# Attentions 1 and 2 of a fused transformer chain: score products on four row tiles at a time, and another sequence for attention 2

## The chip, the cores and the metric

One core of a Trainium2 chip runs the whole program in one launch. The metric is the device time of one execution in microseconds (us), from runs of the kernel; smaller is better. The kernel before took 1576.42 us (median of three runs, 1574.07 to 1576.71).

## The reference, cut to what matters

Four layers follow one another on x (16 batches, 100 rows, 256 features) and a context (16 batches, 361 rows, 256 features). Layer 0 has a causal self-attention with 16 heads of 16 features, a cross-attention to the context with the same heads, and a feed-forward part, each with a residual and a normalisation. Layers 1 to 3 (self- and cross-attention with 4 heads, gated feed-forward parts, a scan over 100 steps beside an 8-head cross-attention, a last attention to the context) are not touched by the change. What the change touches is this, twice, with `causal=True` and keys from x, then with `causal=False` and keys from the context:

```python
s = jnp.einsum('bhqe,bhke->bhqk', q, k) * (1.0 / math.sqrt(D_MODEL))
if causal:
    s = jnp.where(mask, s, -jnp.inf)
w = jax.nn.softmax(s, axis=-1)
o = jnp.einsum('bhqk,bhke->bhqe', w, v)
```

## The kernel before, in words

The activations are kept transposed (features on the 128 partitions, two chunks of 128 features), four batches of 100 rows side by side (a group, 400 columns). The program is a list per engine, written in the same order for TensorE (PE), ScalarE (ACT), VectorE (DVE) and GpSimd (POOL), with counting semaphores between them. Attention 1 is called `s0` in the code and attention 2 `c0`. Each has 16 batches, and each batch b is a row of small pieces whose order stands in `ORDER` (line 144):

- `T0..T7`: scores of batch b+1 in bf16, only to find the largest score of each query (`pe_tops`, line 503). A top is two matmuls, on two 32-row tiles of the array (a head pair needs 32 rows) and into two PSUM banks; DVE takes the maxima of both (line 1476). In `s0` there are two tops of eight score matmuls, each begun by two matmuls that add the causal mask (line 515).
- `X`: the maxima are transposed by PE (`pe_turn`, line 535), and DVE makes rows of them (line 1487).
- `R0..R5`: the scores of b with keys on the partitions, in fp32 (`pe_scores`, line 538). A round is two matmuls that subtract the maxima (line 557) and four fp32 products (eight matmuls in the trace, line 561), on two row tiles and into two banks; ACT then takes the exponential (line 1136). `s0` has two rounds.
- `V0..V2` and `K0`, `K1`: values of b+1 and keys of b+2 (lines 439 and 489), moved out of PSUM by ACT (lines 1107, 1086, 1090).
- `p0` and `P1` (in `s0` `P0` and `P1`): products of the exponentials with the values (line 600), for feature chunk 0 of b in this batch and for chunk 1 of b-1 in the next. Then `n0` and `n1`: ACT and DVE divide by the sums (lines 1118 to 1521).
- `F`: one slot for work of the groups beside this one: the output products (`y`, two), mean and variance of the normalisation, and the queries of the next group (`q`, two). `POST_AT` and `PRE_AT` say in which slot of a group the outputs and the queries begin. With 3 slots a batch, a group of `c0` has 12 slots, and six hold a product of PE.

PSUM has eight banks. A `Ring` hands them out in turn, and PE waits before a use until the work that last read the bank is done. `wide["c0"]` gives pairs (0,1), (2,3), (4,5) to tops, rounds and keys; `lin["c0"]` is bank 6 alone, for V, F and X; `held` is bank 7, for the sums of `p0` and `P1`. In `s0`, `wide` has two pairs and `lin` three banks. A batch of `c0` takes 15 pairs from its ring (8 tops, 6 rounds, 1 for both keys), so each piece has the same pair in every batch.

Of the kernel before, what the change touches and what calls it, by code (L numbers as in the profile page):

```python
# [16 lines left out]
DC = D // P  # L17
# [101 lines left out]
for a in ATT.values():  # L119
# [23 lines left out]

ORDER = {
# [5 lines left out]
}  # L150
POST_AT = {"s0": 3, "c0": 0, "s1": 2, "c1": 0, "c2": 6}
PRE_AT = {"s0": 11, "c0": 4, "s1": 4, "c1": 3, "c2": 1}
NORM_OF = {"s0": "n1", "c0": "n2"}
AFTER = {"f0": "c0", "f1": "s1", "f2": "c1"}
FINAL = ("c2", B - 1)
# [44 lines left out]
def build(nc, book, x_in, ctx_in, vec_in, const_in, src_in, w0_in, w1_in, w2_in, tw_in, out, spill):  # L200
    known = book.known
    with ExitStack() as ctx:
# [98 lines left out]
        def mark(track, point, by=1):  # L301

            counts[track] += by
            book.marks[point] = (track, counts[track])
            book.totals[track] = counts[track]
            return by
# [39 lines left out]
                book.banks[use] = b  # L346
                return b

        lin = {"s0": Ring([4, 5, 6]), "c0": Ring([6]), "s1": Ring([4, 5, 6]), "c1": Ring([4, 5, 6]), "c2": Ring([4, 6]), "c2 fill": Ring([6]), "": Ring([6, 7])}
        wide = {"s0": Ring([0, 2], 2), "c0": Ring([0, 2, 4], 2), "s1": Ring([0, 2], 2), "c1": Ring([0, 2], 2), "c2": Ring([0, 2], 2)}  # L350
        held = Ring([7])
        flow = Ring([0, 1, 2, 3, 4, 5])
# [36 lines left out]
        def queries_of(t, b, i, c):  # L389
            if ATT[t]["e"] == 2:  # L390
                return QM[tile_rows(t, i), masks_slot(t, b), c, :, :]
            return QO[tile_rows(t, i), q_slot(t, b // GB), c, b % GB * S:(b % GB + 1) * S]
# [110 lines left out]
        def pe_tops(pe, t, b, j):  # L503

            a = ATT[t]
            if due(f"{t} qh{b}"):
                pe.wait_ge(pool_results, at(f"{t} qh{b}"))
            i0, of = a["tops"][j]
            if a["self"]:
                if due(f"{t} kh{b // GB} 1"):  # L510
                    pe.wait_ge(act_results, at(f"{t} kh{b // GB} 1"))
                bk = wide[t].take(pe, f"{t} s{b} {j}", (f"{t} m{b} {j}",) * 2)
                if a["causal"]:
                    for d in range(2):
                        nc.tensor.matmul(PS[0:S, bk + d, 0:N], IDB[0:S, 0:S], NEGB[:, :, :], start=True, stop=False)
                for slot in range(a["slots"]):
                    c, e = divmod(slot, a["e"])
                    for d in range(2):
                        i = nc.tensor.matmul(PS[0:S, bk + d, slot * S:(slot + 1) * S], queries_bf(t, b, i0 + d, c, e), keys_bf(t, b, i0 + d, c, e),
                                             start=not a["causal"], stop=not a["causal"] or slot == a["slots"] - 1)  # L520
            else:
                c, e = of
                if due(f"{t} kh{b} {c}"):
                    pe.wait_ge(act_results, at(f"{t} kh{b} {c}"))
                bk = wide[t].take(pe, f"{t} s{b} {j}", (f"{t} m{b} {j}",) * 2)
                for d in range(2):
                    i = nc.tensor.matmul(PS[0:S, bk + d, 0:C], queries_bf(t, b, i0 + d, c, e), keys_bf(t, b, i0 + d, c, e), start=True, stop=True)  # L527
            i.then_inc(products_ready, mark("pe", f"{t} s{b} {j}"))

        def pe_turn(pe, t, b):  # L530

# [5 lines left out]
        def pe_scores(pe, t, b, r):  # L537

            a = ATT[t]
            if a["e"] == 2:  # L540
                if due(f"{t} qm{b}"):
                    pe.wait_ge(pool_results, at(f"{t} qm{b}"))
            if due(f"{t} mb{b}"):
                pe.wait_ge(dve_results, at(f"{t} mb{b}"))
            whole = f"{t} k{b // GB} 1 out" if a["self"] else f"{t} k{b} 1 out"
            if due(whole):
                pe.wait_ge(act_results, at(whole))
            i0, of = a["rounds"][r]
            bk = wide[t].take(pe, f"{t} st{b} {r}", (f"{t} p{b} {r}",) * 2)
            n = a["e"] * S  # L550
            kn = a["keys"][of[0][1]][1]
            c0, c1 = of[0][0], of[-1][0] + 1
            chunks = len(of) // (c1 - c0)
            for d in range(2):
                rows = tile_rows(t, i0 + d)
                maxima = MB[rows, b % 2, c0 * n:c1 * n].rearrange("p (c n) -> p c n", n=n)
                nc.tensor.matmul(PS[0:kn, bk + d, 0:len(of) * n], ONEB[rows, 0:kn],  # L557
                                 maxima.unsqueeze(2).broadcast_to([a["tile"], c1 - c0, chunks, n]), start=True, stop=False)
            for m, (c, kc) in enumerate(of):
                for d in range(2):  # L560
                    i = nc.tensor.matmul(PS[0:kn, bk + d, m * n:(m + 1) * n], keys_of(t, b, i0 + d, c, a["keys"][kc][0], kn), queries_of(t, b, i0 + d, c),  # L561
                                         start=False, stop=m == len(of) - 1)
            i.then_inc(products_ready, mark("pe", f"{t} st{b} {r}"))

        def pe_values(pe, t, b, c):


            a = ATT[t]
            lastk = len(a["keys"]) - 1
            if due(f"{t} v{b} {lastk} out"):  # L570
                pe.wait_ge(act_results, at(f"{t} v{b} {lastk} out"))
            r = max(a["place"][i, (c, kc)][0] for i in range(a["tiles"]) for kc in range(lastk + 1))
            if a["causal"]:
                if due(f"{t} pm{b} {r}"):
                    pe.wait_ge(pool_results, at(f"{t} pm{b} {r}"))
            else:
                if due(f"{t} p{b} {r}"):
                    pe.wait_ge(act_results, at(f"{t} p{b} {r}"))
            summed = t in DS and (t, b) != FINAL
            if summed:  # L580
                if due(f"{t} ds{b}"):
                    pe.wait_ge(pool_results, at(f"{t} ds{b}"))
            if c:
                bk = book.banks[f"{t} o{b}"]
            elif (t, b) == FINAL:
                bk = wide[t].take(pe, f"{t} o{b}", (f"{t} on{b}",) * 2)
            else:
                bk = held.take(pe, f"{t} o{b}", f"{t} nu{b}" if a["narrow"] else f"{t} on{b}")
            heads = [(i, e) for i in range(a["tiles"]) for e in range(a["e"])]
            for part in range(2):  # L590
                o = (2 * c + part) * S if a["narrow"] else (DC * part + c) * S
                if part and summed:
                    for i, e in heads:
                        mm = nc.tensor.matmul(PS[head_rows(t, i, e), bk, o:o + S], ones_of(t, P), DS[t][:, b % DS[t].shape[1], i, c, e * S:(e + 1) * S],
                                              start=True, stop=True)
                    continue
                for kc, (k0, kn) in enumerate(a["keys"]):
                    for i, e in [(i, part) for i in range(a["tiles"])] if a["narrow"] else heads:
                        lhs = values_of(t, b, kc, kn, i, c, e) if part == 0 or a["narrow"] else ones_of(t, kn)
                        mm = nc.tensor.matmul(PS[head_rows(t, i, e), bk, o:o + S], lhs, probs_of(t, b, i, c, kc, kn, e),  # L600
                                              start=kc == 0, stop=kc == lastk)
            mm.then_inc(products_ready, mark("pe", f"{t} o{b} {c}"))
# [39 lines left out]
        def pe_open(pe, t):  # L642
# [12 lines left out]
            for j in range(max(len(a["keys"]), len(a["tops"]))):  # L655
                if j < len(a["keys"]):
                    pe_vals(pe, t, 0, j)
                if j < len(a["tops"]):
                    pe_tops(pe, t, 0, j)
                yield  # L660
            if not a["self"]:
                for m in range(DC):
# [6 lines left out]
        def pe_close(pe, t):  # L669

            for c in range(DC):
                if not (t == "c0" and c == 0):
                    pe_values(pe, t, B - 1, c)
            yield

# [59 lines left out]
        def pe_attention(pe, t, step):  # L735
            if t == "c2":
                lin[t] = Ring([4])
            for g in range(NG):
                fill = pe_fill(pe, t, g)
                for b in range(g * GB, (g + 1) * GB):  # L740
                    for kind, n in tokens(t, b):
                        if kind == "R":
                            pe_scores(pe, t, b, n)
                        elif kind == "p":
                            pe_values(pe, t, b, n)
                        elif kind == "P" and b:
                            pe_values(pe, t, b - 1, n)
                        elif kind == "P" and t == "c0":
                            for c in range(DC):
                                pe_values(pe, "s0", B - 1, c)  # L750
                        elif kind == "T" and b + 1 < B:
                            pe_tops(pe, t, b + 1, n)
                        elif kind == "X" and b + 1 < B:
                            pe_turn(pe, t, b + 1)
                        elif kind == "V" and b + 1 < B:
# [1460 lines left out]
```

## Time and profile before

| | us |
|---|---|
| median of three runs | 1576.42 (1574.07 to 1576.71) |
| span of the profiled execution, first to last instruction | 1575.2 |
| PE busy | 1513.1 (96%) |
| DVE busy | 772.8 (49%) |
| ACT busy | 669.6 (43%) |
| POOL busy | 263.8 (17%) |

For the profiled execution the record has its span and no other time. The span is 1.2 us below the median and within the three runs. Matmuls are pipelined, and a busy time of PE counts the drain of each matmul too, so a PE that is busy for 96% of the span is not at its peak for 96%. In the trace, `s0` runs from about 40 to 192 us (the end of it holds the opening of `c0`), and `c0` from 192 to about 455.5 us. A transpose X of PE (line 535) marks the batches of `c0`: those of one group, the third, end at 344.91, 363.98, 379.76 and 396.24 us.

### The profile page before, as it was taken

To read this page: it belongs to the slowest core of one execution; us is meant where nothing else is said; L and a number is where in the kernel's file an instruction comes from. 1 tells how busy PE (TensorE), PEld (TensorE's weight loads), DVE (VectorE), ACT (ScalarE), POOL (GpSimd) and SP (SyncE) were. 2 spreads that over 40 slices of the span, in tenths; PEclk is the share of its full clock that TensorE was granted. 3 is DMA by queue.
4 is the path that set the end of the run, shared out by engine and by line. 5 is a ranking of instruction groups with operands and counts; after the bars stand their busy time and mean duration, and the time that the engine had idled before them with its cause. 6 is when DMAs were issued, how large, how long until landed. Compare 5 with 4: busy or idle time off the path is not lost.

```text
span 1575.2 us, 28723 instructions
## 1 busy us (share of the span) xinstructions
PE 1513.1 (96%) x12256; PEld 976.3 (62%) x12256; DVE 772.8 (49%) x1572; ACT 669.6 (43%) x1401; POOL 263.8 (17%) x443
## 2 busy tenths in 40 slices
PE   9899899999999999999999999999899999999998
PEld 8555566666655556555577775555466666655576
DVE  1677767766643246311133442233777777762132
ACT  2565655656553433111243431223554444442344
POOL 1433301001000001000022220000154554410000
PEclk9999999999999999999999999999999999999999
DMA  4311000000000020000010000000000000020032
GB/s 160 103 59 39 11 28 2 2 1 2 2 28 0 0 81 1 21 0 0 31 51 1 1 2 27 0 0 7 27 2 2 2 2 2 2 79 0 0 92 64
DMA packets 19562, 36.85 MB, mean 23 GB/s; under 512 B 2058, under 2 KB 17386, under 8 KB 18282
## 3 DMA queue, kind: packets, MB, share of 16 engines
q1 hardware_dynamic: 19434, 35.01, 6.7%
q8 instruction: 96, 1.57, 0.4%
q14 instruction: 32, 0.26, 0.1%
HBM read 33.36 MB, written 1.64 MB: 22 GB/s over the span
## 4 chain that ended last, share of the span: by engine, by line
PE 84%; DVE 11%; ACT 3%; issue 1%; DMA 0%; SPq 0%; DVEq 0%; ACTq 0%
PE psum L439 39%; PE psum L796 11%; PE psum L489 8%; PE psum L600 6%; PE psum L561 5%; DVE maxima L1476 3%; PE psum L527 3%; PE psum L901 2%; DVE denoms L1515 2%; PE psum L557 2%; PE psum L929 1%; PE psum L910 1%; DVE t L1586 1%; PE psum L942 1%; PE psum L894 1%; DVE q_then_o L1521 1%
## 5 line engine op out<-in xcount | busy, mean ns | idle before, releaser
L1476 DVE TENSOR_REDUCE maxima<-psum 100x2 f32<-100x722 f32 (+3 forms) x332 | 244.8, 758 | 111.5 <-PE psum L527 96.2
L439 PE MATMUL psum<-x_resid,weights 128*128 128x400 f32 x832 | 292.7, 502 | 5.5 <-ACT values L1107 1.9
L439 PEld LDWEIGHTS psum<-x_resid,weights 128*128 128x128 f32 x832 | 155.7, 190 | 122.9 <-ACT values L1107 3.6
L1136 ACT ACTIVATE probs<-psum 128x800 f32<-128x800 f32 (+3 forms) x224 | 167.9, 789 | 102.1 <-PE psum L561 101.1
L796 PE MATMUL psum<-weights 128*128 128x400 f32 x512 | 174.8, 499 | 0.7 <-DVE maxima L1476 0.7
L439 PE MATMUL psum<-weights,ctx_t 128*128 128x256 f32 (+1 forms) x576 | 156.7, 396 | 2.1 <-ACT values L1107 0.8
L796 PEld LDWEIGHTS psum<-weights 128*128 128x128 f32 x512 | 97.2, 190 | 75.1 <-DVE maxima L1476 0.8
L489 PE MATMUL psum<-ctx_t,weights 128*128 128x361 f32 x384 | 140.7, 492 | 2.1 <-DVE weights L1707 0.8
L439 PEld LDWEIGHTS psum<-weights,ctx_t 128*128 128x128 f32 (+1 forms) x576 | 99.4, 184 | 42.0 <-issue 10.3
L1058 ACT ACTIVATE weights<-psum 128x400 f32<-128x400 f32 (+2 forms) x80 | 38.0, 476 | 205.1 <-PE psum L439 205.0
L561 PE MATMUL psum<-q_masked,keys 32*128 32x200 f32 (+4 forms) x1408 | 119.5, 328 | 0.0
L1107 ACT ACTIVATE values<-psum 128x256 f32<-128x256 f32 (+2 forms) x176 | 67.8, 385 | 113.5 <-PE psum L439 78.4
L600 PE MATMUL psum<-probs,values 128*32 128x100 f32 (+5 forms) x3328 | 111.9, 252 | 0.9 <-DVE q_then_o L1534 0.3
L1934 POOL TENSOR_TENSOR q_masked_bf<-q_then_o,ones 128x200 bf16<-128x200 f32 x48 | 25.3, 529 | 506.4 <-ACT q_then_o L1058 444.2
L1707 DVE TENSOR_TENSOR weights<-psum,weights 128x400 f32<-128x400 f32 x64 | 36.8, 574 | 138.0 <-PE psum L439 119.7
L561 PEld LDWEIGHTS psum<-q_masked,keys 32*128 32x128 f32 (+4 forms) x1408 | 102.3, 177 | 0.8
L600 PEld LDWEIGHTS psum<-probs,values 128*32 128x32 f32 (+5 forms) x3328 | 84.8, 114 | 22.4 <-issue 19.9
L489 PEld LDWEIGHTS psum<-ctx_t,weights 128*128 128x128 f32 x384 | 71.3, 198 | 35.4 <-issue 8.7
L1058 ACT ACTIVATE weights<-psum,vectors 128x400 f32<-128x400 f32 x80 | 46.3, 593 | 96.4 <-PE psum L439 95.3
L1487 DVE TENSOR_TENSOR max_rows<-psum,constants 128x400 bf16<-128x400 f32 (+1 forms) x80 | 39.0, 488 | 78.2 <-PE psum L535 77.6
L1586 DVE RECIPROCAL t<-t 128x400 f32<-128x400 f32 x20 | 52.9, 2647 | 45.9 <-ACT t L1157 45.9
L557 PE MATMUL psum<-max_rows,ones_bf 32*128 32x400 bf16 (+5 forms) x448 | 72.3, 340 | 1.5 <-DVE maxima L1476 1.2
(159 smaller groups left out, 2151.0 us busy)
## 6 DMA issues: line engine op xcount, KB each, us to landing
weights<-in_w SPq DMA_DIRECT2D x2, 3072.0 KB, 9.7
staged<-in_ctx SPq DMA_DIRECT2D x32, 128.0 KB, 2.1
values<-in_ctx SPq DMA_DIRECT2D x32, 128.0 KB, 2.2
weights<-in_w SPq DMA_DIRECT2D x3, 1024.0 KB, 4.8
weights<-in_src SPq DMA_DIRECT2D x1, 2368.0 KB, 13.3
weights<-in_w SPq DMA_DIRECT2D x1, 2048.0 KB, 8.2
weights<-in_tw SPq DMA_DIRECT2D x2, 1024.0 KB, 5.0
staged<-in_ctx SPq DMA_DIRECT2D x16, 105.0 KB, 2.2
```

The source lines that it names most:

```text
L439: i = nc.tensor.matmul(PS[0:rows, bk, 0:n], lhs, rhs, start=k == 0, stop=k == len(terms) - 1)
L489: i = nc.tensor.matmul(PS[:, bk + m, 0:C], w(WN[t][1], c, m * P, (m + 1) * P), CT[:, b, c, :], start=c == 0, stop=c == DC - 1)
L527: i = nc.tensor.matmul(PS[0:S, bk + d, 0:C], queries_bf(t, b, i0 + d, c, e), keys_bf(t, b, i0 + d, c, e), start=True, stop=True)
L557: nc.tensor.matmul(PS[0:kn, bk + d, 0:len(of) * n], ONEB[rows, 0:kn], maxima.unsqueeze(2).broadcast_to([a["tile"], c1 - c0, chunks, n]), s ...
L561: i = nc.tensor.matmul(PS[0:kn, bk + d, m * n:(m + 1) * n], keys_of(t, b, i0 + d, c, a["keys"][kc][0], kn), queries_of(t, b, i0 + d, c), s ...
L600: mm = nc.tensor.matmul(PS[head_rows(t, i, e), bk, o:o + S], lhs, probs_of(t, b, i, c, kc, kn, e), start=kc == 0, stop=kc == lastk)
L796: i = nc.tensor.matmul(PS[:, bk, 0:N], w(wd, k, m * P, (m + 1) * P), hidden[:, k, :], start=k == 0, stop=k == 7)
L1058: nc.scalar.activation(out, PS[0:rows, bank(use), 0:n], func, **kw).then_inc(act_results, mark("act", point or f"{use} out"))
L1107: nc.scalar.activation(dst, src, ACT.Copy).then_inc(act_results, mark("act", f"{use} out"))
L1136: nc.scalar.activation(PT[0:kn, k % PROBS_KEPT, :, 0:n], PS[0:kn, bk:bk + 2, 0:n], ACT.Exp).then_inc(act_results, mark("act", f"{t} p{b} { ...
L1476: nc.vector.reduce_max(top, src, AX).then_inc(dve_results, mark("dve", f"{t} m{b} {j}"))
L1586: nc.vector.reciprocal(rs, rs).then_inc(dve_results, mark("dve", f"{n} rs{g}"))
```

## The change

- `pe_four_tops` (new, for `s0`): both tops of a batch are one piece. It takes both bank pairs first, then issues the four mask products, then for each slot four score matmuls on four row tiles.
- `pe_scores`: in `s0` and `c0`, rounds r and r+1 (which use row tiles 0,1 and 2,3) are one piece. It takes two bank pairs first, issues four products with the maxima, and then each product on four row tiles in turn. ACT still takes each round by itself.
- `ORDER["c0"]` is another sequence: three tops ahead of `P1`, rounds in pairs, two tops before the first F slot, `X` ahead of `p0`, keys behind the second F slot. `PRE_AT["c0"]` goes from 4 to 1.
- In `c0` the sums of `p0` and `P1` take their bank from `lin["c0"]`, which now has banks 6 and 7, in turn with V, F and X.

```diff
-    "c0": "T0 T1 P1 n0 R0 n1 R1 R2 V0 T2 R3 R4 T3 F T4 T5 R5 V1 K0 F T6 T7 K1 V2 F p0 X",
+    "c0": "T0 T1 T2 n0 P1 n1 R0 R1 V0 R2 R3 T3 V1 T4 R4 R5 T5 F T6 T7 F K0 V2 K1 F X p0",
...
-PRE_AT = {"s0": 11, "c0": 4, "s1": 4, "c1": 3, "c2": 1}
+PRE_AT = {"s0": 11, "c0": 1, "s1": 4, "c1": 3, "c2": 1}
...
-        lin = {"s0": Ring([4, 5, 6]), "c0": Ring([6]), ...
+        lin = {"s0": Ring([4, 5, 6]), "c0": Ring([6, 7]), ...
...
+        def pe_four_tops(pe, t, b, j):
...
+            bks = []
+            for k in (j, j + 1):
+                bk = wide[t].take(pe, f"{t} s{b} {k}", (f"{t} m{b} {k}",) * 2)
+                bks += [bk, bk + 1]
+            for bk in bks:
+                nc.tensor.matmul(PS[0:S, bk, 0:N], IDB[0:S, 0:S], NEGB[:, :, :], start=True, stop=False)
+            for slot in range(a["slots"]):
+                c, e = divmod(slot, a["e"])
+                for i, bk in enumerate(bks):
+                    mm = nc.tensor.matmul(PS[0:S, bk, slot * S:(slot + 1) * S], queries_bf(t, b, i, c, e), keys_bf(t, b, i, c, e),
+                                          start=False, stop=slot == a["slots"] - 1)
+                    if slot == a["slots"] - 1 and i % 2:
+                        mm.then_inc(products_ready, mark("pe", f"{t} s{b} {j + i // 2}"))
...
             i0, of = a["rounds"][r]
-            bk = wide[t].take(pe, f"{t} st{b} {r}", (f"{t} p{b} {r}",) * 2)
+            rounds = (r, r + 1) if a["narrow"] else (r,)
+            bks = []
+            for k in rounds:
+                bk = wide[t].take(pe, f"{t} st{b} {k}", (f"{t} p{b} {k}",) * 2)
+                bks += [bk, bk + 1]
...
             for m, (c, kc) in enumerate(of):
-                for d in range(2):
-                    i = nc.tensor.matmul(PS[0:kn, bk + d, m * n:(m + 1) * n], keys_of(t, b, i0 + d, c, a["keys"][kc][0], kn), queries_of(t, b, i0 + d, c),
+                for d, bk in enumerate(bks):
+                    i = nc.tensor.matmul(PS[0:kn, bk, m * n:(m + 1) * n], keys_of(t, b, i0 + d, c, a["keys"][kc][0], kn), queries_of(t, b, i0 + d, c),
                                          start=False, stop=m == len(of) - 1)
-            i.then_inc(products_ready, mark("pe", f"{t} st{b} {r}"))
+                    if m == len(of) - 1 and d % 2:
+                        i.then_inc(products_ready, mark("pe", f"{t} st{b} {rounds[d // 2]}"))
...
-                bk = held.take(pe, f"{t} o{b}", f"{t} nu{b}" if a["narrow"] else f"{t} on{b}")
+                bk = (lin[t] if t == "c0" else held).take(pe, f"{t} o{b}", f"{t} nu{b}" if a["narrow"] else f"{t} on{b}")
...
                         if kind == "R":
-                            pe_scores(pe, t, b, n)
+                            if not ATT[t]["narrow"] or n % 2 == 0:
+                                pe_scores(pe, t, b, n)
```

## Rows read from the trace of the kernel before

**Rows 1.** The page: busy times of the engines, and the chain's shares by engine.
```profile
PE 1513.1 (96%) x12256; PEld 976.3 (62%) x12256; DVE 772.8 (49%) x1572; ACT 669.6 (43%) x1401; POOL 263.8 (17%) x443
PE 84%; DVE 11%; ACT 3%; issue 1%; DMA 0%; SPq 0%; DVEq 0%; ACTq 0%
```

**Rows 2.** Stretches of attention 2: length, busy of PE, PEld, DVE, ACT, POOL, clock, DMA.
```profile
259.84:328.04 68.20, 65.47 (x801) 43.89 (x797) 46.37 (x67) 39.81 (x69) 6.66 (x8) 0.97 0.01 2
379.76:396.24 16.48, 15.69 (x194) 10.61 (x194) 10.13 (x15) 8.67 (x16) 1.66 (x2) 0.90 0.01 2
428.71:444.49 15.78, 12.81 (x194) 8.84 (x190) 13.75 (x18) 10.87 (x16) 0.00 (x0) 1.00 0.00 1
444.49:455.50 11.01, 10.84 (x213) 8.36 (x214) 3.55 (x8) 6.23 (x11) 0.00 (x0) 1.00 0.01 3
```

**Rows 3.** PE in order of time, a batch of attention 2 without filled slots: start, length.
```profile
380.00 0.36 PE L527 MATMUL psum<-keys_bf,q_masked_bf 32*100 32x361 bf16 x4
380.29 1.24 PE L600 MATMUL psum<-probs,values 128*32 128x100 f32 x48
381.46 0.34 PE L557 MATMUL psum<-max_rows,ones_bf 32*128 32x400 bf16 x2
...
381.66 0.34 PE L557 MATMUL psum<-max_rows,ones_bf 32*128 32x400 bf16 x2
381.81 0.86 PE L561 MATMUL psum<-q_masked,keys 32*128 32x200 f32 x14
382.37 0.37 PE L557 MATMUL psum<-max_rows,ones_bf 32*105 32x400 bf16 x2
...
383.35 1.13 PE L439 MATMUL psum<-weights,ctx_t 128*128 128x256 f32 x4
...
386.22 0.54 PE L527 MATMUL psum<-keys_bf,q_masked_bf 32*100 32x361 bf16 x4 [0.32 <-DVE maxima L1476]
387.13 0.35 PE L527 MATMUL psum<-keys_bf,q_masked_bf 32*100 32x361 bf16 x2 [0.37 <-ACT probs L1136]
387.58 0.34 PE L557 MATMUL psum<-max_rows,ones_bf 32*128 32x400 bf16 x2
...
388.53 1.75 PE L439 MATMUL psum<-weights,ctx_t 128*128 128x256 f32 x4
390.07 2.49 PE L489 MATMUL psum<-ctx_t,weights 128*128 128x361 f32 x4
...
392.79 1.48 PE L489 MATMUL psum<-ctx_t,weights 128*128 128x361 f32 x4
```

**Rows 4.** The half-clock stretch of that batch; granted clock third from last.
```profile
388.90:392.30 3.40, 3.40 (x8) 1.92 (x6) 0.26 (x1) 0.97 (x2) 1.46 (x2) 0.50 0.02 5
```

**Rows 5.** PE in order of time, one filled slot of attention 2.
```profile
351.74 1.61 PE L439 MATMUL psum<-t,ones_mean 128*128 128x400 f32 x4
```

**Rows 6.** Chain of waits, attention 2, a batch with the normalisation's reciprocal: start, length.
```profile
374.42 2.57 DVE t L1586
...
377.01 1.06 DVE t L1591 x2
```

**Rows 7.** DVE in order of time, the batch of Rows 3.
```profile
382.45 0.43 DVE L1508 SCALAR_TENSOR_TENSOR second_heads<-psum,constants,second_heads 128x200 f32<-128x200 f32 x1
...
385.26 0.90 DVE L1476 TENSOR_REDUCE maxima<-psum 100x2 f32<-100x722 f32 x1
386.61 2.54 DVE L1476 TENSOR_REDUCE maxima<-psum 100x2 f32<-100x722 f32 x3 [0.45 <-PE psum L527]
```

**Rows 8.** ACT in order of time, the batch of Rows 3.
```profile
382.53 2.29 ACT L1136 ACTIVATE probs<-psum 128x800 f32<-128x800 f32 x3 [0.19 <-PE psum L561]
...
385.51 1.56 ACT L1136 ACTIVATE probs<-psum 105x800 f32<-105x800 f32 x2 [0.41 <-PE psum L561]
```

**Rows 9.** Chain of waits, attention 1: a full batch, then a light one.
```profile
90.79 2.88 PE psum L439 x8
...
105.14 1.81 DVE maxima L1476 x2
```

**Rows 10.** PE in order of time, both tops of the full batch of attention 1.
```profile
93.52 0.50 PE L515 MATMUL psum<-scan_state,ident_bf 100*100 100x400 bf16 x2
...
94.26 0.54 PE L515 MATMUL psum<-scan_state,ident_bf 100*100 100x400 bf16 x2
```

More of the change, by code:

```diff
@@ L347, in take @@
                 return b
-        lin = {"s0": Ring([4, 5, 6]), "c0": Ring([6]), "s1": Ring([4, 5, 6]), "c1": Ring([4, 5, 6]), "c2": Ring([4, 6]), "c2 fill": Ring([6]), "": Ring([6, 7])}
+        lin = {"s0": Ring([4, 5, 6]), "c0": Ring([6, 7]), "s1": Ring([4, 5, 6]), "c1": Ring([4, 5, 6]), "c2": Ring([4, 6]), "c2 fill": Ring([6]), "": Ring([6, 7])}
         wide = {"s0": Ring([0, 2], 2), "c0": Ring([0, 2, 4], 2), "s1": Ring([0, 2], 2), "c1": Ring([0, 2], 2), "c2": Ring([0, 2], 2)}
@@ L512, in pe_tops @@
                 bk = wide[t].take(pe, f"{t} s{b} {j}", (f"{t} m{b} {j}",) * 2)
-                if a["causal"]:
-                    for d in range(2):
-                        nc.tensor.matmul(PS[0:S, bk + d, 0:N], IDB[0:S, 0:S], NEGB[:, :, :], start=True, stop=False)
                 for slot in range(a["slots"]):
@@ L519, in pe_tops @@
                         i = nc.tensor.matmul(PS[0:S, bk + d, slot * S:(slot + 1) * S], queries_bf(t, b, i0 + d, c, e), keys_bf(t, b, i0 + d, c, e),
-                                             start=not a["causal"], stop=not a["causal"] or slot == a["slots"] - 1)
+                                             start=True, stop=True)
             else:
@@ L528, in pe_tops @@
             i.then_inc(products_ready, mark("pe", f"{t} s{b} {j}"))
+        def pe_four_tops(pe, t, b, j):
+            a = ATT[t]
+            if due(f"{t} qh{b}"):
+                pe.wait_ge(pool_results, at(f"{t} qh{b}"))
+            keys_made = f"{t} kh{b // GB} 1"
+            if due(keys_made):
+                pe.wait_ge(act_results, at(keys_made))
+            bks = []
[11 more added lines that the diff above has]
+                        mm.then_inc(products_ready, mark("pe", f"{t} s{b} {j + i // 2}"))
         def pe_turn(pe, t, b):
@@ L553, in pe_scores @@
             chunks = len(of) // (c1 - c0)
-            for d in range(2):
+            for d, bk in enumerate(bks):
                 rows = tile_rows(t, i0 + d)
                 maxima = MB[rows, b % 2, c0 * n:c1 * n].rearrange("p (c n) -> p c n", n=n)
-                nc.tensor.matmul(PS[0:kn, bk + d, 0:len(of) * n], ONEB[rows, 0:kn],
+                nc.tensor.matmul(PS[0:kn, bk, 0:len(of) * n], ONEB[rows, 0:kn],
                                  maxima.unsqueeze(2).broadcast_to([a["tile"], c1 - c0, chunks, n]), start=True, stop=False)
             for m, (c, kc) in enumerate(of):
-                for d in range(2):
-                    i = nc.tensor.matmul(PS[0:kn, bk + d, m * n:(m + 1) * n], keys_of(t, b, i0 + d, c, a["keys"][kc][0], kn), queries_of(t, b, i0 + d, c),
+                for d, bk in enumerate(bks):
+                    i = nc.tensor.matmul(PS[0:kn, bk, m * n:(m + 1) * n], keys_of(t, b, i0 + d, c, a["keys"][kc][0], kn), queries_of(t, b, i0 + d, c),
                                          start=False, stop=m == len(of) - 1)
-            i.then_inc(products_ready, mark("pe", f"{t} st{b} {r}"))
+                    if m == len(of) - 1 and d % 2:
+                        i.then_inc(products_ready, mark("pe", f"{t} st{b} {rounds[d // 2]}"))
         def pe_values(pe, t, b, c):
@@ L658, in pe_open @@
                 if j < len(a["tops"]):
-                    pe_tops(pe, t, 0, j)
+                    if not a["causal"]:
+                        pe_tops(pe, t, 0, j)
+                    elif j % 2 == 0:
+                        pe_four_tops(pe, t, 0, j)
                 yield
@@ L671, in pe_close @@
             for c in range(DC):
-                if not (t == "c0" and c == 0):
+                if c or "p0" not in ORDER[t]:
                     pe_values(pe, t, B - 1, c)
@@ L748, in pe_attention @@
                         elif kind == "P" and t == "c0":
-                            for c in range(DC):
+                            for c in (n,) if "P0" in ORDER[t] else range(DC):
                                 pe_values(pe, "s0", B - 1, c)
                         elif kind == "T" and b + 1 < B:
-                            pe_tops(pe, t, b + 1, n)
+                            if not ATT[t]["causal"]:
+                                pe_tops(pe, t, b + 1, n)
+                            elif n % 2 == 0:
+                                pe_four_tops(pe, t, b + 1, n)
                         elif kind == "X" and b + 1 < B:
```

## The prediction

> **What bounds the kernel now.** I read the page first: PE is busy for 96% of the span, DVE and ACT for half of it, and the chain that ended last runs on PE for 84%, on DVE for 11% [rows 1]. But busy PE rows hold their drain, so the stage itself has to be read. The stretches come next [rows 2]: a whole group of attention 2 takes 68.20 us, and its last batch, which has no filled F slot, 16.48 us at a mean clock of 0.90. PE in order of time then shows what fills that batch [rows 3]. A matmul that needs the same array tiles starts some 0.17 us after the one before, while each row is 0.33 us long. Three pieces wait: T3 (386.22) for a maximum, T5 (387.13) for an exponential, the last round (387.58) for a maximum again. Counted from when PE could have gone on these are about 0.5, 0.6 and 0.3 us, and X waits 0.2. From 388.90 to 392.30 PE has the lower of its two clock levels, 1.2 GHz (0.50) [rows 4]: K0 takes 2.49 us where K1 takes 1.48, V1 1.75 where V0 takes 1.13 [rows 3], together 1.6 us. So PE's own work in a light batch is 16.5 - 1.6 - 1.6 = 13.3 us. A filled F slot costs PE 1.5 us (the row of 1.61 less its drain [rows 5]); six per group make 9.0, and 4 x 13.3 + 9.0 = 62.2 of 68.2 us are work. PE is the bound; 4.4 us of waits and 1.6 us of clock are the rest. DVE's longest job in a group, the reciprocal of 2.57 us and its two products of 1.06 us, today stands ahead of the last maxima and so ahead of X [rows 6].
>
> **Rounds in pairs.** Today R0 and R1 take 0.91 us together (381.46 to 382.37), R2 alone 0.98 (to V0 at 383.35), R3 and R4 as R0 and R1, 0.91, and R5 alone 0.95 (387.58 to 388.53) [rows 3]: 3.75 us a batch. That two neighbours cost no more than one alone is because they already overlap: R1's maxima products start at 381.66, ahead of 14 of the 16 fp32 matmuls of the two rounds. After the change there are three pairs. A pair cannot cost less than its four products on one tile, 4 x 0.17 + 0.18 = 0.86, nor more than two lone rounds, 1.9; it is nearest to the 0.91 and 0.95 that the rows show, and I take 0.95: 3 x 0.95 = 2.85, so 0.9 us less per batch, from R2 and R5 having a partner at last.
> The Trainium skill, "TensorE: Matmul & The Clock Gate", section "The mechanism", says that matmuls start and end in strict program order and only weight loads run ahead. By that rule six rounds would cost 5.7 us today and the pairing would save 2.85 us a batch, 46 us in 16 batches, which would put the kernel near 1530. The trace does not agree: the start at 381.66 is out of program order [rows 3], so I keep 0.9.
>
> **The new sequence, from T0 = 0 in a light batch.** Durations: top to maximum 0.39 us (386.22 to 386.61), maxima 0.82 apart, a maximum to what it frees 0.97 [rows 3, 7]; last product of a round to its exponential 0.38, 0.73 between exponentials, 0.88 from an exponential's start to what it frees [rows 3, 8]; the division holds DVE for 2.8 (382.45 to 385.26) [rows 7].
> T0, T1 and T2 end at 0.5, P1 (1.17 us [rows 3]) at 1.65. The first pair of rounds takes the bank pairs of m0 and m1; m1 frees its pair at 0.39 + 0.82 + 0.97 = 2.2. **PE waits 0.5**, with V0 and all that follows queued behind. Pair to 3.1, V0 to 4.2, exponentials from 3.25 and 4.0. R2/R3 need m2 and the first exponential (4.13): no wait. T3 at 5.0, V1 to 6.3, T4; R4/R5 need the fourth exponential, 6.86: **0.35 wait**. T5 at 7.7. T6 and T7 need the fifth and sixth exponential, 8.8 and 9.55: **1.25 wait**, unless a filled slot stands there, as in three of four batches; then that slot costs 0.25 instead of 1.5. K0, V2, K1, X, p0 follow without one, since two banks in turn are free in time where one was before (an evacuation by ACT, V2's then X's, ends before its bank comes round).
> Work per batch is 13.3 - 0.9 = 12.4. A group: 4 x 12.4 + 9.0 + 4 x (0.5 + 0.35) + 1.25 in the batch without a filled slot there. I add 0.45 for p0 of the first batch, which needs the bank of the last query piece, still with ACT, and 0.7 for the last batch: the reciprocal and its products [rows 6] now stand behind the last maxima and ahead of the rows that X makes, so m0 of the next batch is late by that; they no longer hold X. Sum 64.4 us against 68.2. Other moves are free: the wait of V1 for the division's second step (done by 3.7, V1 at 5.3), masks on POOL (queries come a batch earlier), the last group's bank 7, which `s0` still uses while `c0` opens (freed within the same half batch).
>
> **The clock.** The 1.6 us per group in today's 68.2 come in the batch with neither a filled slot nor a free pipe. The new light batch waits more (2.8 with the 0.7) in a shorter time, but has V1 in full array width between its tops and rounds. I cannot say which way; I count half, 0.8 us: 65.2. Both ends, 64.4 and 66.0, stay in the range. That is 3.0 us less in each of three groups, 9.0. In the last group there are no query pieces and no more keys at the end: batches 12 and 13 (396.24 to 428.71, 32.5 us) become 16.25 + 14.75 = 31.0, and batches 14 and 15 (15.78 + 11.01 us [rows 2]) lose some 1.0, because what the reciprocal no longer delays in one it delays in the other. That is 2.5.
>
> **Attention 1.** Its full batch, one in four, is all PE between its rounds and X (the 2.88 us of fill at 90.79 stand in the chain), its others wait for DVE: the chain there runs through the division and two maxima, 1.81 us at 105.14 [rows 9]. In the full batch a top costs 0.74 (93.52 to 94.26) [rows 10]. Two cost 1.5; as one piece they need two more mask products than one top, 0.34, so 1.1, 0.45 less (bounds 0, if four tiles gain nothing, and 0.74). The rounds lose R1's lag of 0.2. Four full batches: 4 x 0.65 = 2.6. In the others the tops start with the second exponential instead of the first, and are there just as DVE comes to them: nothing, or a few tenths either way.
>
> **Sum.** 9.0 + 2.5 + 2.6 = 14.1 us off the profiled span of 1575.2, 1561.1; with the 1.2 us between span and median 1562.3, so 1562 against 1576.42.
>
> **The rivals.**
> (a) The waits eat the work saved. Every pair now needs two bank pairs free at once, and each of them hangs on ACT's exponentials. For it: 2.1 us of waits in the new light batch against 1.6 now. If each of the three pairs waits 0.3 us longer than worked out, 0.9 a batch are gone, 14 us: 1576, no change. Against: ACT is busy for 8.67 of 16.48 us [rows 2], so an exponential is late by latency only, and that is measured.
> (b) Slower, by the clock. PE does the same in bursts with idle stretches between, and if the half-clock stretch [rows 4] comes in every batch of attention 2 instead of every fourth, it costs 16 x 1.6 = 25.6 instead of 4.8, of which 2.4 are in my sum: 1562 + 23 = 1585. It decides from about 10 of 16 batches up. For it: more idle time per batch. Against: today no batch of attention 2 with a filled slot has it in its steady groups.
> (c) More: the half-clock stretches vanish and the waits at T0's maxima and T6 are half of what I have: 2.4 + 16 x 0.4 = 9 more: 1553.
> (d) The pairing does nothing that overlap does not do already (a pair at 1.25 instead of 0.95), and only sequence and second bank count: 0.9 x 16 = 14.4 less gain, partly hidden in waits for ACT, so some 8: 1570.
>
> **Chances.** Forecast (1557 to 1567) 0.46; (a) 0.14; (b) 0.10; (c) 0.14; (d) 0.16. A measurement of this kernel can tell about 0.2%, 3.2 us, from no change. Faster than 1573.3: forecast, (c), (d) but for its upper end, some of (a): 0.74. Within: most of (a) and that end: 0.14. Slower: (b) and a little of (a): 0.12. The range from 1551 to 1576 leaves out (b) and the tail below (c). The likeliest case's own range is 1557 to 1567.
>
> **What would show it.** PE in order of time: a pair of rounds 0.9 to 1.0 us long, three per batch; a wait of a few tenths ahead of the first pair, put down to a maximum, and in the light batch one ahead of T6 put down to an exponential. The X marks of a middle group 65 us apart, its batches near 19.7, 14.75, 14.75 and 15.2. The reciprocal behind the last maxima. In attention 1 only one batch in four shorter. I am wrong if a pair takes over 1.2 us (the overlap was all there was to have), if the waits of PE in a middle group exceed 8 us, or if half-clock stretches come more than once per group.

## The result, and the profile after

The kernel after takes 1571.78 us (median of six runs, 1570.43 to 1572.44) against 1576.54 in the same session: ratio 0.9966, 95% interval 0.9954 to 0.9977. It is faster by 4.8 us, a third of the 14.4 that I forecast from the median. The direction and the range held, the size did not. The profiled run of after is the fastest of the six (1570.43, span 1568.7), so its span falls by 6.5 us where the medians fall by 4.8; 1.35 of these 1.7 us are its lead over the median.

The page of after, busy times and the chain's shares by engine, answers to [rows 1]:

```profile
PE 1487.6 (95%) x12256; PEld 955.5 (61%) x12256; DVE 773.3 (49%) x1572; ACT 668.8 (43%) x1401; POOL 263.6 (17%) x443
PE 85%; DVE 9%; ACT 5%; issue 1%; DVEq 0%; ACTq 0%
```

The same number of instructions, 25.5 us less of busy PE, and yet only 6.5 us less of span: PE idles more. To see where, I set the X marks of both traces side by side (X is line 555 now) and added the first down product of the feed-forward part that follows attention 2:

| stretch, us of the profiled runs | before | after | change | forecast |
|---|---|---|---|---|
| to the first X of attention 2 (attention 1) | 192.01 | 191.35 | -0.66 | -2.6 |
| three whole groups of attention 2 | 204.23 | 192.21 | -12.02 | -9.0 |
| batches 12 and 13 | 32.47 | 30.84 | -1.63 | -1.5 |
| batch 14 | 15.78 | 13.23 | -2.55 | together |
| batch 15 and on to the first down product | 23.32 | 31.27 | +7.95 | -1.0 |
| from there to the end | 1107.4 | 1109.8 | +2.4 | 0 |

The stretches of after, with the columns of [rows 2]: a middle group, its light batch, batch 14, batch 15 with what follows it, and the half-clock stretch in there. Under it the one of before that answers to the fourth.

```profile
319.16:383.56 64.40, 59.00 (x797) 38.56 (x796) 46.39 (x67) 39.81 (x69) 6.65 (x8) 1.00 0.01 2
368.09:383.56 15.47, 12.88 (x194) 8.65 (x193) 12.10 (x18) 10.91 (x18) 1.66 (x2) 1.00 0.01 3
...
414.40:427.63 13.23, 11.71 (x190) 7.55 (x189) 10.29 (x16) 9.15 (x15) 0.00 (x0) 1.00 0.01 1
427.63:458.90 31.27, 26.48 (x298) 17.23 (x298) 12.03 (x20) 13.89 (x21) 0.00 (x0) 0.84 0.10 35
433.30:443.50 10.20, 7.54 (x91) 5.51 (x92) 2.37 (x5) 5.43 (x7) 0.00 (x0) 0.50 0.01 2
```

```profile
444.49:467.81 23.32, 23.14 (x249) 15.20 (x250) 8.55 (x17) 11.19 (x18) 0.00 (x0) 1.00 0.14 47
```

The three steady groups came out as forecast: a middle one takes 64.40 us (the forecast without clock loss was 64.4), with batches of 18.77, 15.41, 14.75 and 15.47 where 19.7, 14.75, 14.75 and 15.2 were forecast, and the half-clock stretch of [rows 4] is gone from it. Its light batch on PE in order of time, which answers to [rows 3]:

```profile
368.27 1.24 PE L625 MATMUL psum<-probs,values 128*32 128x100 f32 x48
369.45 0.51 PE L524 MATMUL psum<-keys_bf,q_masked_bf 32*100 32x361 bf16 x6
369.88 1.24 PE L625 MATMUL psum<-probs,values 128*32 128x100 f32 x48
372.45 0.35 PE L581 MATMUL psum<-max_rows,ones_bf 32*128 32x400 bf16 x4 [1.32 <-DVE maxima L1508]
372.62 0.86 PE L585 MATMUL psum<-q_masked,keys 32*128 32x200 f32 x16
373.40 1.13 PE L439 MATMUL psum<-weights,ctx_t 128*128 128x256 f32 x4
374.49 0.38 PE L581 MATMUL psum<-max_rows,ones_bf 32*105 32x400 bf16 x4
...
375.38 0.32 PE L524 MATMUL psum<-keys_bf,q_masked_bf 32*100 32x361 bf16 x2
...
377.19 0.35 PE L581 MATMUL psum<-max_rows,ones_bf 32*128 32x400 bf16 x4
...
378.06 0.35 PE L524 MATMUL psum<-keys_bf,q_masked_bf 32*100 32x361 bf16 x2
379.15 0.36 PE L524 MATMUL psum<-keys_bf,q_masked_bf 32*100 32x361 bf16 x2 [0.74 <-ACT probs L1168]
379.88 0.35 PE L524 MATMUL psum<-keys_bf,q_masked_bf 32*100 32x361 bf16 x2 [0.37 <-ACT probs L1168]
```

The first pair of rounds lasts 0.95 us (372.45 to 373.40) as booked, the other two, up to the top that follows them, 0.89 and 0.87. Ahead of the first pair PE waits for a maximum, and T6 and T7 wait for exponentials. The waits of PE in that group (total, times, longest) are:

```profile
PE psum L581 <- DVE maxima L1508: 3.1, 4, 1.3
PE psum L524 <- ACT probs L1168: 1.1, 2, 0.7
PE psum L625 <- ACT q_then_o L1090: 0.6, 1, 0.6
```

They add up to 4.8 us; by the same count the group before has 2.6. What was missed lies at the end of attention 2. There the chain of waits runs on DVE and ACT (start, length):

```profile
427.57 2.57 DVE t L1618
...
430.17 0.59 DVE t L1623
...
430.78 1.33 ACT x_resid L1196 x2
432.11 0.31 ACT second_heads L1150
432.42 0.31 ACT second_heads L1151
...
432.75 1.28 ACT L1168
...
434.05 0.85 ACT probs L1168
...
434.94 0.58 PE psum L581 x4
435.52 1.35 PE psum L585 x16
...
439.73 2.16 PE psum L625 x48
...
444.26 1.17 PE psum L625 x48
```

Read from the top: the normalisation's reciprocal and its products stand on DVE between the last maximum and the rows that X makes, then ACT's affine step, the second halves of the heads and a reload of the table of functions (the 1.28 us at 432.75) stand ahead of the first exponential. Only then do the pairs of rounds go on, two exponentials at a time. From 433.3 to 443.5 PE has 1.2 GHz (0.50), and the 48 products of one chunk hold the chain for 2.16 us there; the other chunk's 48, behind the stretch, hold it for 1.17. In the kernel before, the reciprocal stood ahead of the last maxima [rows 6] and the six exponentials followed each other without a gap (446.97 to 451.45):

```profile
446.97 4.48 ACT L1136 ACTIVATE probs<-psum 128x800 f32<-128x800 f32 x6 [0.19 <-PE psum L561]
```

### The profile page after: what moved, and what is told of

Its sections match the earlier page's. It is cut to its first block, busy times and chain, and to the rows that moved or that the text cites. A ratio compares the mean times of both kernels' runs of the same rounds, so it can differ in the third digit from the quotient of the medians.

```text
span 1568.7 us, 28764 instructions
## 1 busy us (share of the span) xinstructions
PE 1487.6 (95%) x12256; PEld 955.5 (61%) x12256; DVE 773.3 (49%) x1572; ACT 668.8 (43%) x1401; POOL 263.6 (17%) x443
## 4 chain that ended last, share of the span: by engine, by line
PE 85%; DVE 9%; ACT 5%; issue 1%; DVEq 0%; ACTq 0%
PE psum L439 39%; PE psum L828 11%; PE psum L489 8%; PE psum L585 6%; PE psum L625 5%; DVE maxima L1508 3%; PE psum L581 3%; ACT probs L1168 3%; PE psum L524 2%; PE psum L933 2%; PE psum L961 1%; PE psum L942 1%; DVE t L1618 1%; PE psum L926 1%; PE psum L974 1%
## 5 line engine op out<-in xcount | busy, mean ns | idle before, releaser
L489 PE MATMUL psum<-ctx_t,weights 128*128 128x361 f32 x384 | 137.5, 484 | 2.1 <-DVE weights L1739 0.8
L585 PE MATMUL psum<-q_masked,keys 32*128 32x200 f32 (+4 forms) x1408 | 97.3, 334 | 0.0
L585 PEld LDWEIGHTS psum<-q_masked,keys 32*128 32x128 f32 (+4 forms) x1408 | 80.2, 181 | 0.1
L524 PE MATMUL psum<-keys_bf,q_masked_bf 32*100 32x361 bf16 (+1 forms) x448 | 66.3, 348 | 7.6 <-ACT probs L1168 4.0
```

The lines of the kernel that those rows point to most:

```text
L489: i = nc.tensor.matmul(PS[:, bk + m, 0:C], w(WN[t][1], c, m * P, (m + 1) * P), CT[:, b, c, :], start=c == 0, stop=c == DC - 1)
L585: i = nc.tensor.matmul(PS[0:kn, bk, m * n:(m + 1) * n], keys_of(t, b, i0 + d, c, a["keys"][kc][0], kn), queries_of(t, b, i0 + d, c), start ...
```

## The experiments

The theory after the comparison: the new sequence and the second bank gave what the steady groups gained, and it was lost again at the end of attention 2, in waits and in clock. The rivals: that the four row tiles gave the gain (the prediction's own reading), or that attention 1 lost it. What an experiment does not name stays as in the kernel that it starts from. The runs fall into four sessions, in which the kernel before took 1576.4 to 1577.4 us; each ratio is to the kernel before of its own session, and differences from the kernel after go across sessions.

**Attention 1's part alone** (the kernel before, with paired rounds and four tops in `s0` only).

```diff
-            bk = wide[t].take(pe, f"{t} st{b} {r}", ...
+            rounds = (r, r + 1) if t in ("s0",) else (r,)
...
+                    elif j % 2 == 0:
+                        pe_four_tops(pe, t, 0, j)
```

> Attention 1 alone as changed (four tops at a time, its two rounds as one piece); attention 2 as before. Theory of the end (attention 2 gained what was worked out and gave most of it back in its last batch, attention 1 gained almost nothing): 0.5 to 1 us off, some 1575.8, its full batches 0.2 to 0.6 us shorter and the first batch 1 us longer. Rival, the forecast's own term: 2.6 us off, 1574.

Measured: 1578.02 us, ratio 1.0014 (1.0005 to 1.0023). By itself this part makes the kernel slower by some 1.6 us, which neither theory expected. The first batch takes 17.17 instead of 16.38. The first full batch takes 10.20 instead of 10.85, all of the 0.65 that was booked; the next two take 10.56 instead of 10.80. The second of the three (10.80, now 10.56, as in the kernel after) shows why 0.65 became 0.24: there its rounds save 0.20 (from the first maxima product to the fill, 1.19 to 0.99) and its tops 0.42 (1.53 to 1.11), as worked out, but the fill behind each of them takes 0.17 and 0.22 longer until the next piece starts.

**The two halves of attention 1's part, each alone.**

> The kernel before, with the rounds of attention 1 alone in pairs on four row tiles; its tops stay one by one as before, attention 2 is as before. Theory A (neighbouring rounds overlap by themselves, so a pair gains nothing): a full batch of attention 1 takes 10.80 to 10.85 us as before, within 0.1, the first 16.38; the time is that of the kernel before within 1 us (1576 to 1578). Rival B (the lag of R1, booked at 0.2 per full batch in the prediction, is saved): full batches near 10.6, time 0.8 to 1.5 us less.

> The kernel before, with the tops of attention 1 alone as one piece of four row tiles and two bank pairs; its rounds stay one by one, attention 2 is as before. Theory A (the four tops are all that attention 1's part does: they wait for the second exponential instead of the first, which costs the first batch 0.8 us, and save 0.24 to 0.6 in a full batch): first batch 17.1 to 17.2, full batches 10.2 to 10.6, and the time that of attention 1's part as a whole, 0 to 2 us above the kernel before. Rival B (the cost comes from the rounds that wait for two bank pairs): first batch 16.4, full batches 10.1 to 10.4, time 1 to 2.5 us below the kernel before.

Measured: 1578.56 us for the rounds (1.0012, 0.9997 to 1.0026) and 1579.01 for the tops (1.0012, 1.0002 to 1.0021), both beside 1577.39. With the rounds alone the full batches are 10.58 to 10.64, so the lag saved is real, 0.2 each (rival B); the first batch's 17.55, which neither theory expected, holds a half-clock stretch (38.9 to 42.3) that neither the kernel before nor the tops-only one has there. In the median nothing is left of it. With the tops alone the first batch is 17.17, without such a stretch, and the full ones 10.36 and 10.56, as theory A has it: the first batch's 0.8 is the price of the tops, which wait for both bank pairs. The tops-only kernel, waits of PE in the first batch (total, times, longest):

```profile
PE psum L541 <- ACT probs L1168: 0.8, 1, 0.8
PE psum L555 <- DVE maxima L1508: 0.3, 1, 0.3
```

**Pairs of rounds in the old sequence** (the kernel before, with `rounds = (r, r + 1)` in `c0` only; sequence, banks and attention 1 as before).

> Only the rounds of attention 2 in pairs, in the sequence, banks and query slot of before; attention 1 as before. If pairing by itself saves the 0.9 us per batch that the forecast booked under it: some 1562 to 1566. Theory that the pairing saves by adjacency, which the old sequence does not give without new waits (the second pair now waits for the first exponential, the third for the fourth): within 3 us of 1576.5, with PE waits ahead of the second and third pair.

Measured: 1618.85 us, ratio 1.0269 (1.0255 to 1.0283), 42 us slower. A middle group takes 79.32 instead of 68.20. PE in order of time, its second batch:

```profile
291.67 0.86 PE L588 MATMUL psum<-q_masked,keys 32*128 32x200 f32 x16
293.54 0.38 PE L584 MATMUL psum<-max_rows,ones_bf 32*105 32x400 bf16 x4 [1.01 <-DVE denoms L1547]
293.73 0.88 PE L588 MATMUL psum<-q_masked,keys 32*105 32x200 f32 x16
...
296.95 0.35 PE L584 MATMUL psum<-max_rows,ones_bf 32*128 32x400 bf16 x4 [1.01 <-ACT probs L1171]
```

The pair works as fast as in the kernel after, but it stands idle for a microsecond before it, because two bank pairs must be free at once and the second hangs on an exponential (the first wait is put down to the division). Both theories were wrong about the time. PE's waits in that group are 13.9 us, against 2.6 in the group of [rows 2]; its mean clock is 0.94 (0.97 before). Pairing in the old sequence is a loss.

**The whole change with single rounds in attention 2.**

```diff
-            rounds = (r, r + 1) if a["narrow"] else (r,)
+            rounds = (r, r + 1) if t in ("s0",) else (r,)
```

> The whole change, but in attention 2 each round is its own piece again (two row tiles, one bank pair), in the new sequence, in which two rounds always stand side by side. If four row tiles in one piece are what saves: 0.9 us x 16 lost, some 1584 to 1586. Theory that two neighbouring rounds overlap by themselves: 1571 to 1574, a middle group within 2 us of 64.4.

Measured: 1569.82 us, ratio 0.9959 (0.9945 to 0.9973), not to be told from the whole change (the profiled run is the slowest of the five, 1573.30). A middle group takes 64.59 against 64.40: the four row tiles are worth 0.05 us a batch net, not 0.9. PE in order of time, two of the light batch's pairs of neighbours, and under it the waits of PE in the group:

```profile
379.72 0.37 PE L581 MATMUL psum<-max_rows,ones_bf 32*105 32x400 bf16 x2
379.94 0.33 PE L585 MATMUL psum<-q_masked,keys 32*105 32x200 f32 x2
379.95 0.37 PE L581 MATMUL psum<-max_rows,ones_bf 32*105 32x400 bf16 x2
380.11 0.89 PE L585 MATMUL psum<-q_masked,keys 32*105 32x200 f32 x14
380.84 0.32 PE L524 MATMUL psum<-keys_bf,q_masked_bf 32*100 32x361 bf16 x2
...
382.44 0.34 PE L581 MATMUL psum<-max_rows,ones_bf 32*128 32x400 bf16 x2
...
383.51 0.36 PE L524 MATMUL psum<-keys_bf,q_masked_bf 32*100 32x361 bf16 x2
```

```profile
PE psum L524 <- ACT probs L1168: 0.9, 2, 0.5
PE psum L625 <- ACT q_then_o L1090: 0.6, 1, 0.6
PE psum L581 <- DVE maxima L1508: 0.5, 1, 0.5
```

Two rounds that the code issues one after the other, on other row tiles, run beside each other: the second's maxima products start at 379.95, ahead of 14 of the first's and its own fp32 matmuls, and both take 1.12 us, the next two 1.07; the batch's first two, which start 0.72 apart, take 1.67 (376.99 to 378.66). A pair on four row tiles is quicker, 0.95, 0.89 and 0.87 in the same three places. But PE waits for 4.8 us in a group of the kernel after and for 2.0 here, so what the pairs save is spent on waiting for two bank pairs at once. Neighbours do as well. The Trainium skill, "TensorE: Matmul & The Clock Gate", section "The mechanism", has matmuls in strict program order; by that these two would follow each other. The trace disagrees here as it did at 381.66 [rows 3].

**One bank instead of two** (the whole change, `lin["c0"]` bank 6 alone, the sums in bank 7), and **the second bank alone** (the kernel before with these two lines and nothing else):

```diff
-        lin = {"s0": Ring([4, 5, 6]), "c0": Ring([6]), ...
+        lin = {"s0": Ring([4, 5, 6]), "c0": Ring([6, 7]), ...
...
-                bk = held.take(pe, f"{t} o{b}", ...
+                bk = (lin[t] if t == "c0" else held).take(pe, f"{t} o{b}", ...
```

> The whole change, but V, F and X of attention 2 have bank 6 alone and its value products bank 7 alone, as before. Theory that the sequence saves (neighbouring rounds overlap, maxima ahead of the reciprocal): a middle group stays under 67 us instead of 64.4, from waits of the query pieces on one bank (y1, q0 and X about 2 us in the first batch of a group), 1574 to 1580. Rival, the second bank saves: a middle group at 68 or more, 1585 and up.

> Kernel before, with banks 6 and 7 in turn for V, F, X and the value products of attention 2 and nothing else. Theory that the sequence saves: the one wait of 0.5 us per group on the moving of values goes, 1574 to 1577. Rival, the second bank saves: 1566 or less.

Measured: one bank 1576.79 us (ratio 0.9996, 0.9985 to 1.0008), all of the gain gone; the second bank alone 1571.87 (0.9970, 0.9958 to 0.9981), the gain of the whole change from two lines. A middle group of each, the columns as before, first the one-bank kernel, then the kernel before with the second bank:

```profile
257.58:323.85 66.27, 59.78 (x797) 38.39 (x796) 46.50 (x67) 39.96 (x69) 6.66 (x8) 1.00 0.01 2
```

```profile
256.58:322.27 65.69, 63.49 (x800) 43.05 (x796) 46.37 (x67) 39.81 (x69) 6.67 (x8) 1.00 0.01 2
```

Both have the full clock. Before, without the 1.6 us that its half-clock stretch costs, a group takes 66.6 (the tops-only kernel, with attention 2 as before, has one group without such a stretch: 66.52). So the sequence with one bank gives 0.3, the bank in the old sequence 0.9, both together 2.2; the absent half-clock stretch gives another 1.6 in these groups. The one-bank kernel lies in the range of the theory that the sequence saves, but at the same clock its group is only 0.3 shorter than before; the second bank alone lies between the two theories' ranges, and of its 2.5 us a group most is clock. In the new sequence one bank hurts in the first batch of a group (21.12 instead of 18.77), where PE waits for DVE to read the output products out of it (1.2 us):

```profile
PE psum L439 <- DVE t L1577: 1.2, 2, 0.7
```

**The end of attention 2, first mend** (the whole change; in batch 14 X stands ahead of the normalisation's work, and ACT's affine step comes a batch later).

```diff
+ORDER_LAST = "T0 T1 T2 n0 P1 n1 R0 R1 V0 R2 R3 T3 V1 T4 R4 R5 T5 F T6 T7 V2 X F F p0"
...
+    order = ORDER_LAST if (t, b) == ("c0", B - 2) else ORDER[t]
...
             act_root(act, n, g)
...
+            if (n, g) == ("n2", NG - 2):
+                yield
```

> The whole change; in batch 14 of attention 2 alone X comes right behind V2 and ahead of the reciprocal, and ACT's two affine steps behind it come a batch later, so that neither the rows nor the exponentials of batch 15 wait for the normalisation. Theory of the end: the 5 to 8 us that the last batch lost come back, 1564 to 1567, without the 10 us stretch at half clock near 433 us. Rival (the end is late because no tops and keys are left to fill PE, whatever the order): under 2 us, 1570 or more.

Measured: 1568.89 us, ratio 0.9952 (0.9938 to 0.9965), 2.9 us below the kernel after: less than expected, and the two intervals overlap. The profiled run is the fastest of the five (1565.36). In it, from X to the first down product it takes 26.66 us instead of 31.27. The first pair of rounds starts 2.45 us after X instead of 4.23, but the table reload still stands ahead of the exponentials, and PE waits 2.12 us behind the first pair. Its profile has no half-clock stretch there, though PE stands idle in it too, for 2.12 and 1.02 us (1.71, 2.05 and 1.02 in the kernel after).

**The end with the clock kept up** (the whole change; in batch 15 PE multiplies ones by ones into a bank that is about to be overwritten, 24, 30 and 18 times ahead of the three pairs; the products are not used).

```diff
...
+                    if k == r:
+                        for _ in range({0: 24, 2: 30, 4: 18}[r]):
+                            nc.tensor.matmul(PS[:, bk, 0:P], ONEB[:, :], ONEB[:, :], start=True, stop=True)
...
```

> The whole change, with 24, 30 and 18 small bf16 products of ones (results not used) in the three stretches of batch 15 of attention 2 in which PE waits. Theory that about half of the 8 us lost at the end of attention 2 is PE at half clock after these idle stretches: the half-clock stretch of 10 us is not there, the first feed-forward product after it 3 to 4 us earlier, 1567 to 1569. Rival, it is the waits alone and the clock costs nothing there since PE waits anyway: 1571 to 1573.

Measured: 1569.57 us, ratio 0.9952 (0.9940 to 0.9964), 2.2 us below the kernel after, with overlapping intervals here too; the profiled run is the slowest of the five (1573.62). From X to the first down product, mean clock third from last:

```profile
433.66:462.07 28.41, 27.29 (x369) 18.77 (x370) 12.03 (x20) 13.91 (x21) 0.00 (x0) 1.00 0.11 39
```

The clock is 1.00 instead of 0.84, the first two pairs start as late after X as in the kernel after (4.23 and 7.31 us), and the stretch is 2.9 us shorter. That is what the half clock costs there in the profiles.

**Sequence and second bank alone, and the normalisation late** (rounds and tops one by one, attention 1 as before; variance and reciprocal of the last group but one move three slots back, behind batch 15's exponentials, and the affine step into the feed-forward part).

```diff
-                parts.append(later(POST_AT[t], pe_post(pe, ..., lin["c2 fill" if t == "c2" else t])))
+                parts.append(later(POST_AT[t], pe_post(pe, ..., lin["c2 fill" if t == "c2" else t], 3 * ((t, g) == ("c0", NG - 1)))))
...
+            if (n, g) == ("n2", NG - 2):
+                for _ in range(3):
+                    yield
+                act_root(act, n, g)
+                return
...
+                    parts.append(later(3, act_late_affine(act)))
...
-            for _ in range(4):
+            for _ in range(7 if (n, g) == ("n2", NG - 2) else 4):
                 yield
             dve_scale(dve, n, g)
```

> The new sequence and the second bank of attention 2 alone: no piece on four row tiles (rounds by themselves, attention 1 as before), and variance, reciprocal and affine steps of the third group's normalisation three slots later and in the feed-forward part, so that batch 15 meets no reciprocal and no reload of the exponential's table. If the sequence is what saves and the normalisation what delayed the end: batch 15 and what follows it as before (23.3 us from the last X to the first down product, against 31.3), 1561 to 1566, quicker than the whole change by 6 or more. If four row tiles do save: 1570 or more.

Measured: 1565.38 us, ratio 0.9922 (0.9910 to 0.9934): 11.6 us below the kernel before, 6.4 below the kernel after. It beats both clear of noise. ACT in order of time, from batch 14's last value piece on, shows the mend; then the stretch from X to the first down product:

```profile
430.14 0.43 ACT L1153 ACTIVATE second_heads<-psum,constants 128x200 f32<-128x200 f32 x1 [2.46 <-PE psum L628]
430.47 0.42 ACT L1154 ACTIVATE second_heads<-psum,constants 128x200 f32<-128x200 f32 x1
431.01 4.47 ACT L1171 ACTIVATE probs<-psum 128x800 f32<-128x800 f32 x6
435.51 1.28 ACT L1192 ACT_TABLE_LOAD   x1
```

```profile
427.32:453.54 26.22, 26.02 (x301) 16.90 (x302) 12.17 (x20) 14.64 (x23) 0.00 (x0) 1.00 0.11 42
```

The six exponentials run without a gap, the table reload stands behind them, and PE is busy throughout. The 26.22 are more than the 23.32 of before, but not by a wait: a variance product (1.61) was moved into it, and X now stands ahead of p0, so that both chunks' value products (2.28, where 1.24 stood) fall behind it. Batch 14 is shorter for the same reason, 12.40. Batch 14 and what follows take 38.63 together, against 39.10 before and 44.50 in the kernel after.

## Why the size was wrong, step by step

- **"Rounds in pairs", 0.9 us less per batch: the size of the pieces came out, their worth did not.** The three pairs take 2.7 us a batch as booked, against 3.75 before and 3.9 in the light batch of the kernel with single rounds in the new sequence. But a pair waits for two bank pairs at once, and 2.8 us more of waits a group (4.8 against 2.0) take back most of that: 0.05 us a batch is left, and in the old sequence pairing costs 42 us. The 0.91 that I read for two neighbours ran to the start of a third round; with a top behind them neighbours take 1.12 and 1.07. That waits eat the work saved is rival (a)'s mechanism. Rival (d) was right that only sequence and bank count in the end, but its pair of 1.25 us was not: the pair took 0.95.
- **The sequence's waits: right in sum.** I booked 5.8 us of waits a group, the trace counts 4.8; 64.4 forecast, 64.40 measured. What I didn't see is that most of them are the price of the pairs, and that the group is as short without either.
- **"Two banks in turn free in time": right, and sized too small.** I gave this edit no term of its own. It decides the result: without it the whole change gives nothing in the median.
- **The clock, half counted: it was all gained in the steady groups** (0.8 us a group more than booked). In all six profiles of kernels with two banks no half-clock stretch begins in the three groups, while the six with one bank have one to four there. Why is not shown.
- **"Batches 14 and 15 lose some 1.0" is the step that failed, by 6.4 us.** I reasoned that what the reciprocal no longer delays in one batch it delays in the other. It delayed more there: in the last batch nothing stands behind the waiting PE. Of the 6.4, 2.9 are half clock (the kernel with the clock kept up, 31.27 to 28.41). 3.0 are waits: batch 14 and what follows take 41.64 in that kernel and 38.63 with the late normalisation. Two kernels at full clock there lie between, the one with single rounds with 40.59 and the first mend, which keeps the pairs, with 39.90; as far as such differences of single profiles tell, some 1.0 is the pairs' and 2.0 the normalisation's. The last 0.5 is forecast gain that even the late normalisation doesn't show (38.1 was forecast). The waits were mine to find: the table reload on ACT is in the trace of before (1.28 us at 437.95) and the pairs that take two exponentials at a time are in my own sequence, and I worked out the last batch by analogy instead of piece by piece.
- **Attention 1, 2.6: 0.66 measured, and its part alone costs 1.6.** The two savings per full batch were right (0.20 and 0.42); of the three full batches ahead of the last, one kept them and two gave 0.4 of them back before the next pieces. The first batch, which I left out, costs 0.8 through its tops. The last batch, where attention 2's opening lies, gains 0.87 (12.56 to 11.68), more than the whole 0.66; with attention 1's part alone that batch stays at 12.55.
- **2.4 us at the start of the scan** come from a half-clock stretch (1126.2 to 1133.0) in a part that the change does not touch. It is in the profiles of some kernels here and not of others, one with attention 2 as before among them, so I don't put it down to the change.
- **Open:** the kernel after has a mean clock of 0.988 to 0.991 in all six runs, the kernel before 0.990 to 0.996 in 57, the middle one 0.994. The stretches at the end of attention 2 and in the scan explain the profiled run; where they lie in the other runs no profile shows. Whether this is why the profiled run of after lies 1.35 us below its median was not settled.

The likeliest of my cases was wrong about size. By time the result lies near rival (d)'s 1570, but that is luck: (d) loses 8 us in the steady groups, which in fact gained 3 more than forecast, and the loss lies at the end of attention 2 (6.4), in attention 1 (1.9) and in the scan (2.4).

## What to carry to other kernels

Work out the last turn of a pipelined loop piece by piece, with each engine's own queue: what is hidden in a steady turn stands in the open there. Before merging small pieces to use more of the array, look whether neighbours overlap already; merging makes a piece wait for all its banks at once, and here neighbours did as well. Try the cheap edit alone: two lines for a second bank gave as much as the whole change, and the sequence with that bank and a mended end gave more than twice as much.

## What the runs showed of the hardware

- Matmuls on other row tiles started ahead of earlier ones in program order (379.95 before 14 matmuls that started at 380.11 and later), so two neighbouring rounds, which alone take 0.98 and 0.95 [rows 3], took 1.12 together without any pairing in the code.
- The mean granted clock differs from run to run of one kernel, and the time with it: the mend of the end had one run at 0.994 and 1565.36 us and four at 0.988 or 0.989 and 1568.80 to 1571.12. That is 3 to 6 us, as much as the change is worth, so a saving that one profile shows has to be looked up in the medians too.
